# Maxima, scores and value sums of an attention kernel in one array shape of 32 columns, unrolled, with the value sums in two halves

## What was changed

Max items and scores, so far one matmul of up to 128 columns each, become up to four matmuls of 32 columns, each at its own quarter of the array and of the output's partitions; only the last one raises the semaphore. A call of `weigh` becomes two, each for 256 of the 512 queries, the first at the place of the old call and the second between the third and the fourth score. The loop on TensorE is replaced by plain unrolled code for all 16 units of a layer. The third score now always follows the first half. The other engines' programs stay as they are.

```diff
+    COLS = 32
...
-                if mx_free.turn is not None or mx_free.n > ago:
+                if mx_free.n > ago:
                     pe.wait_ge(s_mx, mx_free.now() - ago)
                 q0 = (qb & 1) * (H * 512) + h * 512 + t * P
                 m0 = MSTART[chunk]
-                ins = pe.matmul(ps[:, bank, 0:MC], Qs[0:MAXROW, bass.ds(q0, P)], ks[0:MAXROW, h, m0:m0 + MC],
-                                start=True, stop=True)
+                for c0 in range(0, P, COLS):
+                    ins = pe.matmul(ps[c0:c0 + COLS, bank, 0:MC], Qs[0:MAXROW, q0 + c0:q0 + c0 + COLS],
+                                    ks[0:MAXROW, h, m0:m0 + MC], start=True, stop=True, tile_position=(0, c0))
                 ins.then_inc(s_mxmm, 1)
...
-                pe.matmul(ps[0:r, SCB + bank, :], ks[0:ROWS, h, kt * P:kt * P + r],
-                          Qs[0:ROWS, bass.ds((qb & 1) * (H * 512) + h * 512, 512)],
-                          start=True, stop=True).then_inc(s_sc, 1)
+                q0 = (qb & 1) * (H * 512) + h * 512
+                for c0 in range(0, r, COLS):
+                    c1 = min(c0 + COLS, r)
+                    ins = pe.matmul(ps[c0:c1, SCB + bank, :], ks[0:ROWS, h, kt * P + c0:kt * P + c1],
+                                    Qs[0:ROWS, q0:q0 + 512], start=True, stop=True, tile_position=(0, c0))
+                ins.then_inc(s_sc, 1)
...
-            def weigh(g, kt, par):
+            def weigh(g, kt, par, half):
...
+                q0 = 256 * half
                 for j in range(4):
-                    ins = pe.matmul(ps[32 * j:32 * j + 32, PVB, :], vs[0:r, kt, 4 * g + j, :], probs[0:r, par, j, :],
-                                    start=(kt == 0), stop=(kt == KT - 1), tile_position=(0, 32 * j))
-                ins.then_inc(s_pv, 1)
+                    ins = pe.matmul(ps[32 * j:32 * j + 32, PVB, q0:q0 + 256], vs[0:r, kt, 4 * g + j, :], probs[0:r, par, j, q0:q0 + 256],
+                                    start=(kt == 0 and half == 0), stop=(kt == KT - 1), tile_position=(0, 32 * j), skip_group_check=True)
+                if half == 1:
+                    ins.then_inc(s_pv, 1)
...
-                    if kt > 0:
-                        if nxt is None:
-                            score(qb, g, kt, 2)
-                        weigh(g, kt - 1, (KT * u + kt - 1) % 2)
-                    else:
-                        if not first:
-                            weigh((g - 1) % G, KT - 1, (KT * u - 1) % 2)
+                    weigh_before(g, kt, u, first, 0)
+                    if kt == 0:
                         turn_max(2)
                     items(2)
-                    if kt == 0 or nxt is not None:
-                        score(qb, g, kt, 2)
+                    score(qb, g, kt, 2)
                     items(3)
+                    weigh_before(g, kt, u, first, 1)
                     if kt == 0:
                         pe.wait_ge(s_mrow, mrow_seen.now())
                     score(qb, g, kt, 3)
...
-                with pe.Fori(0, QB - 1) as it:
...
+                for u in range(G * QB):
+                    qb, g = u // G, u % G
+                    unit(u, qb, g, nxt=((u + 1) // G, (u + 1) % G) if u + 1 < G * QB else None, first=(u == 0),
+                         prep=qb + 1 if g == 1 and qb < QB - 1 else None, post=(g == 0 and qb > 0))
+                for half in range(2):
+                    weigh(G - 1, KT - 1, (KT * G * QB - 1) % 2, half)
```

More of the change, by code:

```diff
@@ L649, in project_q @@
                 for kc in range(NC):
-                    ins = pe.matmul(ps[:, bank, :], wq[:, kc, c * P:(c + 1) * P], xT[:, kc, bass.ds(qb * 512, 512)],
+                    ins = pe.matmul(ps[:, bank, :], wq[:, kc, c * P:(c + 1) * P], xT[:, kc, qb * 512:(qb + 1) * 512],
                                     start=(kc == 0), stop=(kc == NC - 1))
@@ L689, in score @@
                 sc_free.next()
-                if sc_free.turn is not None or sc_free.n > ago:
+                if sc_free.n > ago:
                     pe.wait_ge(s_exp, sc_free.now() - ago)
-                pe.matmul(ps[0:r, SCB + bank, :], ks[0:ROWS, h, kt * P:kt * P + r],
-                          Qs[0:ROWS, bass.ds((qb & 1) * (H * 512) + h * 512, 512)],
-                          start=True, stop=True).then_inc(s_sc, 1)
+                q0 = (qb & 1) * (H * 512) + h * 512
[3 more added lines that the diff above has]
+                                    Qs[0:ROWS, q0:q0 + 512], start=True, stop=True, tile_position=(0, c0))
@@ L696, in _ @@
+                ins.then_inc(s_sc, 1)
             exp_seen = Count()
             osb_seen = Count(-1)
-            def weigh(g, kt, par):
+            def weigh(g, kt, par, half):
                 r = rows(kt)
[L702 to L706, removed]
-                for j in range(4):
-                    ins = pe.matmul(ps[32 * j:32 * j + 32, PVB, :], vs[0:r, kt, 4 * g + j, :], probs[0:r, par, j, :],
-                                    start=(kt == 0), stop=(kt == KT - 1), tile_position=(0, 32 * j))
-                ins.then_inc(s_pv, 1)
+                if half == 0:
+                    pe.wait_ge(s_exp, exp_seen.next(4))
+                    if kt == 0:
+                        osb_seen.next()
+                        if osb_seen.waits():
+                            pe.wait_ge(s_osb, osb_seen.now())
+                q0 = 256 * half
+                for j in range(4):
+                    ins = pe.matmul(ps[32 * j:32 * j + 32, PVB, q0:q0 + 256], vs[0:r, kt, 4 * g + j, :], probs[0:r, par, j, q0:q0 + 256],
+                                    start=(kt == 0 and half == 0), stop=(kt == KT - 1), tile_position=(0, 32 * j), skip_group_check=True)
+                if half == 1:
+                    ins.then_inc(s_pv, 1)
@@ L712, in _, with weigh_before @@
+            def weigh_before(g, kt, u, first, half):
+                if kt > 0:
+                    weigh(g, kt - 1, (KT * u + kt - 1) % 2, half)
+                elif not first:
+                    weigh((g - 1) % G, KT - 1, (KT * u - 1) % 2, half)
             osbT_seen = Count()
@@ L827, in attention @@
                 pe.wait_ge(s_kstack[1], 96 * (layer + 1))
-                unit(0, 0, 0, nxt=(0, 1), first=True)
-                with pe.Fori(0, QB - 1) as it:
[L830 to L841, removed]
+                for u in range(G * QB):
[4 more added lines that the diff above has]
+                    weigh(G - 1, KT - 1, (KT * G * QB - 1) % 2, half)
                 if layer == 0:
```

## The computation

```python
q = (x @ q_w + q_b).reshape(B, N, H, hd).transpose(0, 2, 1, 3)
...
attn = jnp.einsum('bhnd,bhmd->bhnm', q * scale, k)
attn = jax.nn.softmax(attn, axis=-1)
out = jnp.einsum('bhnm,bhmd->bhnd', attn, v)
out = out.transpose(0, 2, 1, 3).reshape(B, N, C)
return out @ proj_w + proj_b
```

## Baseline

| what | value |
|---|---|
| time, median of 3 runs | 1919.62 us (1917.01 to 1921.13) |
| profiled execution, span | 1921.9 us |
| TensorE busy with matmuls | 1738.1 us, 90% of the span |
| TensorE weight loads | 728.3 us, 38% |
| VectorE busy | 1295.1 us, 67% |
| ScalarE busy | 1098.1 us, 57% |
| GpSimd busy | 246.9 us, 13% |
| chain that ended last | TensorE 85%, DMA 6%, VectorE 3%, ScalarE 3% |

### Its profile

The page is one execution under the profiler, slowest core; times in us unless marked ns, Lnnn a source line. Parts: engine busy times, 40 slices in busy tenths (PEclk is TensorE's granted clock), DMA queues, the critical chain, the costliest instruction groups (busy, mean ns, idle before and its releaser), DMA issues.

```text
span 1921.9 us, 32629 instructions
## 1 busy us (share of the span) xinstructions
PE 1738.1 (90%) x9388; PEld 728.3 (38%) x9388; DVE 1295.1 (67%) x2879; ACT 1098.1 (57%) x2058; POOL 246.9 (13%) x641
## 2 busy tenths in 40 slices
PE   6599999999999999846999999999999995399997
PEld 4323333333333332423333333333333323266765
DVE  5388886888688885435888868887888844612211
ACT  4147775777677777412477767776777782022221
POOL 3031000100010000100310001001000000124332
PEclk8579998999999999966799989999999997599999
DMA  8900300300030000373012003000300005025341
GB/s 181 138 1 17 34 2 3 50 2 1 3 50 1 1 1 1 61 108 49 1 27 24 2 3 51 2 1 19 34 2 2 1 1 197 22 66 128 75 126 22
DMA packets 52880, 72.58 MB, mean 38 GB/s; under 512 B 4106, under 2 KB 44689, under 8 KB 52562
## 3 DMA queue, kind: packets, MB, share of 16 engines
q1 hardware_dynamic: 46552, 61.90, 17.0%
q0 software_dynamic: 6144, 8.39, 2.5%
HBM read 50.62 MB, written 19.66 MB: 37 GB/s over the span
## 4 chain that ended last, share of the span: by engine, by line
PE 85%; DMA 6%; DVE 3%; ACT 3%; issue 2%; POOL 1%; SPq 1%; ACTq 0%; POOLq 0%; DVEq 0%
PE ps L708 22%; PE ps L667 22%; PE ps L692 20%; PE ps L970 6%; PE ps L989 6%; PE ps L678 2%; PE ps L733 2%; PE ps L650 2%; DMA query_stack<-q_parts_scratch 1%; DMA w_out<-in_L_xattn_Wo_dram 1%; DMA k_parts_scratch<-key_stack 1%; DMA q_parts_scratch<-parts 1%; ACT probs_or_tokens L1075 1%; PE ps L619 1%; PE ps L718 1%
## 5 line engine op out<-in xcount | busy, mean ns | idle before, releaser
L1274 DVE TENSOR_REDUCE max_of_chunks<-ps 128x1 f32<-128x401 f32 x2048 | 1047.3, 568 | 261.9 <-PE ps L667 251.2
L1075 ACT ACTIVATE probs_or_tokens<-ps 128x512 f32<-128x512 f32 (+1 forms) x1664 | 881.2, 598 | 327.3 <-PE ps L692 315.9
L667 PE MATMUL ps<-key_stack,query_stack 96*128 96x401 bf16 x2048 | 679.5, 353 | 31.4 <-DMA query_stack<-q_parts_scratch 30.0
L692 PE MATMUL ps<-query_stack,key_stack 99*128 (+2 forms) x1664 | 616.7, 386 | 24.2 <-issue 11.0
L708 PE MATMUL ps<-probs_or_tokens,values_and_ones 128*32 128x512 f32 (+1 forms) x3328 | 452.9, 612 | 2.7 <-ACT probs_or_tokens L1075 1.4
L667 PEld LDWEIGHTS ps<-key_stack,query_stack 96*128 (+1 forms) x2048 | 199.6, 99 | 552.2 <-DVE max_of_chunks L1274 308.4
L692 PEld LDWEIGHTS ps<-query_stack,key_stack 99*128 99x128 bf16 (+1 forms) x1664 | 164.4, 100 | 207.3 <-ACT probs_or_tokens L1075 50.8
L515 POOL TENSOR_TENSOR max_parts<-zero_column,max_work 128x4 bf16<-128x4 f32 (+1 forms) x96 | 19.9, 208 | 1041.7 <-DVE max_work L1279 1041.7
L970 PE MATMUL ps<-query_stack,key_stack 128*128 128x512 f32 x256 | 115.8, 607 | 0.7 <-ACT query_stack L1185 0.7
L989 PE MATMUL ps<-key_stack 128*128 128x256 f32 x512 | 113.5, 380 | 0.0
L708 PEld LDWEIGHTS ps<-probs_or_tokens,values_and_ones 128*32 128x32 f32 (+1 forms) x3328 | 66.1, 108 | 122.2 <-issue 67.3
(11 more groups left out here) (164 smaller groups left out, 907.5 us busy)
## 6 DMA issues: line engine op xcount, KB each, us to landing
key_stack<-in_L_ffn_W_dram SPq DMA_DIRECT2D x16, 1024.0 KB, 9.6
query_stack<-q_parts_scratch SPq DMA_DIRECT2D x48, 256.0 KB, 9.4
key_stack<-k_parts_scratch SPq DMA_DIRECT2D x24, 400.2 KB, 13.6
q_parts_scratch<-parts SPq DMA_DIRECT2D x24, 256.0 KB, 2.4
k_parts_scratch<-key_stack SPq DMA_DIRECT2D x4, 1200.8 KB, 10.4
x_resident<-in_x_dram SPq DMA_DIRECT2D x1, 2048.0 KB, 10.6
normed_tokens_scratch<-probs_or_tokens SPq DMA_DIRECT2D x4, 512.0 KB, 9.3
out_dram<-x_resident SPq DMA_DIRECT2D x1, 2048.0 KB, 11.8
```

The lines of the kernel that those rows point to most:

```text
L667: ins = pe.matmul(ps[:, bank, 0:MC], Qs[0:MAXROW, bass.ds(q0, P)], ks[0:MAXROW, h, m0:m0 + MC], start=True, stop=True)
L692: pe.matmul(ps[0:r, SCB + bank, :], ks[0:ROWS, h, kt * P:kt * P + r], Qs[0:ROWS, bass.ds((qb & 1) * (H * 512) + h * 512, 512)], start=True ...
L1075: act.activation(probs[0:r, par, j, :], ps[0:r, SCB + bank_of(4 * kt + j)[0], :], ACT.Exp, scale=SCALE).then_inc(s_exp, 1)
L1274: dve.tensor_reduce(mpart[:, r, (n - first) // 4, n % 4:n % 4 + 1], ps[:, bank_of(n)[0], 0:MC], AX.X, ALU.max).then_inc(s_mx, 1)
```

## Measured

Faster: a run takes 3.3% less time than it did.

The changed kernel takes 1856.19 us (1855.16 to 1858.56, 4 runs) beside 1920.38 us of the kernel before, a ratio of 0.9669 with a 95% interval of 0.9654 to 0.9683: 64 us less. Its profiled execution has a span of 1855.2 us.

The account below looks back on a forecast made before the run. The prediction took TensorE to bound the two attention stages. Gains of 75 and 25 us less 29 us added gave 71 us, from 1919.6 to about 1849 us, range 1785 to 1912 us.

Parts of the forecast that it names:

- the main mechanism: TensorE in the attention stages: one array shape removes changes around the value sums, 0.18 x 13 x 32 = 75 us gained.
- the 0.18 us that the distances of the starts had given: Array shape changes around the value sums on TensorE: about 0.08 us ahead and 0.10 us behind, per key tile.
- Four narrow matmuls for the price of one: Maxima and scores on TensorE: four narrow matmuls with loads need 0.14 us, less than the 0.18 us of streaming.
- The rival near 2030 us: Narrow matmuls with separate loads take 60 ns each, 0.24 us a group, adding 157 us in all; chance of slower 0.13.
- The slack of VectorE: VectorE's idle time in the attention stages: about 8 us in each of 32 units before TensorE's gain stops counting.
- The term of 29 us for the transposes and projections: Six or so wide groups per unit now pay the shape change on both sides, 0.15 us each, 29 us added.
- The term of 25 us for the halves and the loop: Halved value sums shorten stretches without new blocks from 1.0 to 0.5 us, loop register arithmetic goes: 25 us gained.

## Looking back

### Why the prediction was right

The forecast was 1849 us, between 1785 and 1912 us, with a gain of 71 us; measured were 1856.19 us and 64 us. The direction and the main mechanism held. That the sum came out within 7 us is in part luck, because terms that were mis-sized offset each other. In what follows, a plain unit is one of four heads and 512 queries without work for the next or the last query block, and the kernel has 32 units in all.

**The main cause.** In a plain unit TensorE bounds the kernel (39.00 of 39.27 us busy before), and each change between matmuls that load 65 or 128 columns and matmuls that load 32 or 3 costs it about 0.10 us. With maxima, scores and value sums in one shape nearly all of these are gone: a kernel with the unrolling and the one shape, and value sums undivided, took 1855.53 us, where the unrolling alone took 1906.59 us and the kernel before, beside them, 1921.22 us. That is 51 of 66 us. A key tile fell from 2.84 to 2.66 us, the 0.18 us that the distances of the starts had given, and a plain unit, with 2 changes instead of 30, from 39.12 to 36.75 us. Two kernels with more changes bear the price out: with wide maxima and scores and the value sums in two halves the shape changes 56 times and the plain unit took 41.76 us, with narrow maxima between wide scores 92 times and 45.17 us. Both are 0.10 us for each further change, and the second was the slower one though it has fewer matmuls than the fast kernels. The Trainium skill, "TensorEngine Tiling (Array Packing)", section "Key Properties", says that a change of the tiling mode drains the engine, and a mere change of the tile does not; these traces agree and put 0.10 us on each change.

**Four narrow matmuls for the price of one.** The prediction took it from the shortest matmuls of the trace, one with its load every 36 ns, that four would fit into the time of one wide one. They do: 0.18 us for a maximum and 0.21 us for a score, as before. The rival near 2030 us, with 60 ns for each, did not come. (Its sum holds only if the 25 us for the halves and the loop are left out: 1920 - 75 + 29 + 157; with them it is 2006 us.) The Trainium skill, "TensorEngine Tiling (Array Packing)", section "Performance Considerations", states an overhead of about 60 cycles for a matmul on this chip; an estimate from it and the engine's higher clock of 2.4 GHz is 25 ns each, 0.10 us for four without their loads, and the trace's 0.18 us for four with their loads does not contradict it.

**The slack of VectorE was smaller than said.** The prediction spread VectorE's 261.9 us of idle time over 32 units and had 8 us in each. In a plain unit VectorE was busy for 34.22 of 39.27 us, so it had 5.0 us, and in the changed kernel it is busy for 33.63 of 36.16 us. The gain of 3.1 us fitted in, and 2.5 us are left.

**The term of 29 us for the transposes and projections was too large.** It counted six groups per unit that would keep the wide shape and now pay on both sides. The transposes of the maxima, three groups a unit, load only 3 columns, so they are narrow. Before, among wide neighbours:

```profile
1217.07 0.38 PE L692 MATMUL ps<-query_stack,key_stack 99*128 x1
1217.38 0.61 PE L678 MATMUL ps<-identity_bf,max_parts 128*3 128x128 bf16 x8
1217.92 0.39 PE L692 MATMUL ps<-query_stack,key_stack 99*128 x1
```

From score to score that is 0.85 us. The score alone takes 0.22 us, and eight transposes of 128 columns take 0.44 us at a score's pace for 512 columns. The 0.19 us left over are the two changes: this group was paying already. In the changed kernel four transposes and two maxima stand between a half of the value sums and the next score (1211.17 to 1212.15 us, 0.98 us); 0.43 + 2 x 0.18 us of that are the half and the maxima, and the 0.19 us left are no more than four transposes at that pace. With two of the three groups among wide neighbours before, that gives back some 0.4 us a unit, an estimate of 13 us in all. What pays in every unit is the one group of full transposes of the attention result, after:

```profile
1216.04 0.39 PE L698 MATMUL ps<-query_stack,key_stack 99*32 99x512 bf16 x4
1216.37 0.66 PE L735 MATMUL ps<-identity,attn_T 128*128 128x128 f32 x4
1216.95 0.40 PE L698 MATMUL ps<-query_stack,key_stack 99*32 99x512 bf16 x4
```

That is 0.33 us for the score ahead of it and 0.58 us for the transposes instead of 0.22 and 0.44 us: 0.25 us, or 8 us in 32 units. The projections pay as well. A unit with the two projections of the next queries fell by the one shape only from 42.82 to 41.33 us, and a unit with the four groups for the last query block from 43.46 to 42.25 us, where plain ones fell by 2.37 us; for six units of each kind that is about 12 us. By this estimate some 20 us are paid and 13 us given back, where the prediction had 29 us paid.

**The term of 25 us for the halves and the loop was mis-sized and put to the wrong part.** The unrolling alone brought 14.6 us, 10.6 of them in the four units in which TensorE's loop turned. The halves alone, with wide maxima and scores, lost 80 us against that (1987.01 us), and on top of the one shape they brought nothing that can be measured (1856.19 beside 1855.53 us): 0.6 us in a plain unit, and on the other side more and longer holes.

**A cost that the prediction did not have.** TensorE's instructions grew from 9388 to 23724 matmuls, and the fetches of instructions from 1.56 to 3.05 MB. Five new stretches of 1.5 to 4.8 us appeared in which TensorE stands still for nothing that the profile shows, each within or behind a burst of DMA traffic, and after three of them the clock fell for a while, to 0.50 after the longest. The kernel has six such bursts; five have a hole, where the kernel with undivided value sums (2.62 MB) has a hole at two and the one with the unrolling alone (1.21 MB) at none. The holes lengthen their units by 24 us together, which is most of the distance between 64 us and the 99 us that 32 plain units would have given. For the added instructions the prediction had only their pace, "so four with their loads need 0.14 us", and that held; it set nothing down for holes. That the cause is instructions arriving late is not shown.

### What to carry to other kernels

- Where TensorE is the limit, look at the distances of matmul starts around each place where the width of the loaded columns changes class, and count these places in the order of the instructions. Bringing all neighbours to one class was worth about 0.2 us here for each narrow block among wide ones, and splitting such a block without doing so cost the same again.
- See which class a group is in before saying that it will pay: transposes that load 3 columns were in the narrow one already.
- An average of idle time over a whole kernel is not the slack of a unit: 8 us by the average were 5 us in the plain unit.
- More instructions can be free in steady pace and still come with new stretches in which nothing is issued. After an unrolling, list the stretches without a releaser and see what the DMA engines did ahead of them.
- Where two changes are made together, a run with each alone shows which one carries the gain: here one of the two alone made the kernel 4% slower than the unrolled one.

### What the runs showed of the hardware

- The change of array shape costs 0.10 us in each direction (0.32 instead of 0.22 us after a score, 0.29 instead of 0.18 us after a maximum). Over whole plain units the kernels with 2, 30, 56 and 92 changes took 36.75, 39.12, 41.76 and 45.17 us, 0.085 to 0.10 us for each.
- A group of transposes that loads 3 columns pays these changes among wide matmuls (0.85 us from score to score, of which 0.19 us are the changes) and not among narrow ones.
- Four matmuls of 96 rows by 32 columns, over the same 401 moving columns, cost TensorE the same 0.18 us as one of 128 columns, though the moving operand is given to it four times.
- A standstill of TensorE for 4.8 us was followed by 5 us at a granted clock of 0.50, and one of 2.7 us by at least 4.3 us at 0.50. One of 3.3 us (535.1 to 538.4 us) was followed by a full clock, so the length of the standstill alone does not decide it.
- Two engines with a loop stood at the same four places. With TensorE's loop TensorE stood there for 2.5 to 3.3 us; with TensorE unrolled it waited 2.1 to 2.3 us for VectorE, whose queue stood at the line of its own loop for 2.8 to 3.0 us of "issue" time. No run unrolled VectorE.
